# The order of copies and products at the end of two small attentions, and a residual added by an identity product

### What is the reference?

```python
scores = jnp.einsum('bkgld,bksd->bkgls', q, k) * scale
scores = scores + encoder_attention_mask[:, :, None, :, :]
attn = jax.nn.softmax(scores, axis=-1)
out = jnp.einsum('bkgls,bksd->bkgld', attn, v)
out = out.transpose(0, 3, 1, 2, 4).reshape(b, l, H)
out = out @ Wo + bo
x = out + hidden_state
mu = jnp.mean(x, axis=-1, keepdims=True)
var = jnp.var(x, axis=-1, keepdims=True)
return (x - mu) * jax.lax.rsqrt(var + EPS) * gamma + beta
```

### What was edited?

In the last group of each small attention ScalarE copies heads 1 and 3 and VectorE heads 0 and 2. In that group TensorE turns all four heads before it weighs the group ahead of it, and the output product of that step is moved behind the last weighing. In layer 2 the residual is put into the output bank by a product with the identity, ahead of the first output product; mean, variance and normalisation then read the bank, and the addition by VectorE is gone.

```diff
--- before.py
+++ after.py
@@ -212,7 +212,15 @@
                 self.turns.append(("R", self.ends(k - 2)))
             if 0 <= k - 1 < groups:
                 self.turns += [("T", HG * (k - 1) + r) for r in range(HG)]
-        self.by_act = [what == "R" or n % HG < HG // 2 for what, n in self.turns]
+        self.by_act = [what == "R" or n in self.act_turns(n // HG) for what, n in self.turns]
+
+    def act_turns(self, group):
+
+        heads = range(HG * group, HG * (group + 1))
+        return heads[1::2] if group == self.groups - 1 else heads[:HG // 2]
+
+    def dve_turns(self, group):
+        return [n for n in range(HG * group, HG * (group + 1)) if n not in self.act_turns(group)]
 
     def ends(self, group):
 
@@ -819,8 +827,8 @@
                 def weigh(a, i, values_of):
 
                     s, at = small[a.layer], a.chunk(i)
-                    pe.wait_ge(s["turn_act"], a.count(("T", HG * i + 1)))
-                    pe.wait_ge(s["turn_dve"], a.count(("T", HG * i + 3)))
+                    pe.wait_ge(s["turn_act"], a.count(("T", a.act_turns(i)[-1])))
+                    pe.wait_ge(s["turn_dve"], a.count(("T", a.dve_turns(i)[-1])))
                     if i % a.per == 0 and at:
                         pe.wait_ge(s["feat_done"], at)
                     elif a.layer == "2" and i == 0:
@@ -836,8 +844,13 @@
                 def attention_out(a, at, name):
                     s = small[a.layer]
                     loaded(pe, name)
+                    if a.layer == "2" and at == 0:
+
+                        pe.wait_ge(residual, 6)
+                        pe.matmul(xbank[0:SQ, :], ident[0:SQ, 0:SQ], xr[:, :], start=True, stop=False)
                     pe.wait_ge(s["feat_done"], at + 1)
-                    mm = pe.matmul(xbank[0:SQ, :], feature(at), plain(name, at, 0, D), start=(at == 0), stop=(at == C - 1))
+                    mm = pe.matmul(xbank[0:SQ, :], feature(at), plain(name, at, 0, D),
+                                   start=(at == 0 and a.layer == "1"), stop=(at == C - 1))
                     if at == C - 1:
                         mm.then_inc(sum_done, 1)
 
@@ -850,13 +863,18 @@
                         if k - 1 < a.groups:
                             turn_weights(a, HG * (k - 1))
                             turn_weights(a, HG * (k - 1) + 1)
-                        if 0 <= k - 2 < a.groups:
+
+                        last = k == a.groups
+                        if 0 <= k - 2 < a.groups and not last:
                             weigh(a, k - 2, values_of)
                         if k - 1 < a.groups:
                             turn_weights(a, HG * (k - 1) + 2)
                             turn_weights(a, HG * (k - 1) + 3)
-                        if a.ends(k - 3) is not None:
-                            attention_out(a, a.ends(k - 3), name)
+                        if last:
+                            weigh(a, k - 2, values_of)
+                        for group in {a.groups: [], a.groups + 1: [k - 4, k - 3]}.get(k, [k - 3]):
+                            if a.ends(group) is not None:
+                                attention_out(a, a.ends(group), name)
 
                 for i in range(2):
                     latent("1", "Q", i)
@@ -1153,12 +1171,13 @@
                     for k in range(1, a.groups + 2):
                         if a.ends(k - 2) is not None:
                             scales_out(a, a.ends(k - 2))
-                        if k - 1 < a.groups:
-                            weights_out(a, HG * (k - 1))
+                        mine = a.act_turns(k - 1) if k - 1 < a.groups else ()
+                        for n in mine[:1]:
+                            weights_out(a, n)
                         if k < a.groups:
                             weights(a, HG * k)
-                        if k - 1 < a.groups:
-                            weights_out(a, HG * (k - 1) + 1)
+                        for n in mine[1:]:
+                            weights_out(a, n)
                         if k < a.groups:
                             for r in range(1, HG):
                                 weights(a, HG * k + r)
@@ -1464,8 +1483,8 @@
                             if k < a.groups:
                                 maximum(a, HG * k + r, mask, scale)
                         if k - 1 < a.groups:
-                            weights_out(a, HG * (k - 1) + 2)
-                            weights_out(a, HG * (k - 1) + 3)
+                            for n in a.dve_turns(k - 1):
+                                weights_out(a, n)
                         if a.ends(k - 2) is not None:
                             chunk_out(a, a.ends(k - 2))
                         if k - 1 < len(between):
@@ -1522,13 +1541,12 @@
                 nc.vector.tensor_copy(v3[:, 0, :], v3_banks[0][0:KW, :]).then_inc(v3_out, 1)
                 attend(SMALL["2"], mask2[:, :], 1.0, [])
                 dve.wait_ge(sum_done, 2)
-                add_residual(5, y)
-                mean(4, y)
+                mean(4, xbank[0:SQ, :])
                 dve.wait_ge(ln_dev, 5)
                 nc.vector.reciprocal(rstd[:, :], dev[:, :]).then_inc(ln_rstd, 1)
                 dve.wait_ge(ln_rstd, 5)
                 for h in range(2):
-                    nc.vector.tensor_scalar(xn[:, side(h)], y[:, side(h)], mv[:, 0:1], rstd[:, :], ALU.subtract, ALU.mult
+                    nc.vector.tensor_scalar(xn[:, side(h)], xbank[0:SQ, side(h)], mv[:, 0:1], rstd[:, :], ALU.subtract, ALU.mult
                                             ).then_inc(ln_normed if h else ln_half, 1)
                 turn_out(6, *affine_norm)
```

### Where does the old version spend its time?

The page is one execution under the profiler, slowest core; times in us unless marked ns, Lnnn a source line. Parts: engine busy times, 40 slices in busy tenths (PEclk is TensorE's granted clock), DMA queues, the critical chain, the costliest instruction groups (busy, mean ns, idle before and its releaser), DMA issues.

```text
span 417.4 us, 8875 instructions; the slowest of 8 cores (413.9 to 417.4 us)
## 1 busy us (share of the span) xinstructions
PE 402.6 (96%) x3299; PEld 346.7 (83%) x3299; DVE 259.3 (62%) x571; ACT 234.9 (56%) x568; POOL 83.8 (20%) x142
## 2 busy tenths in 40 slices
PE   7998999999999999999999999999999999999997
PEld 6777998999997889998989988987866987666695
DVE  3666775665677665665756655583595576697532
ACT  4455475464576365555553753583585566598510
POOL 1603342331334031332423232000000400100000
PEclk9999999999999999999999999999999999999999
DMA  7998998363463244343343334478640389900000
GB/s 164 232 275 240 252 293 309 128 208 124 149 188 114 103 176 134 144 132 147 80 151 126 114 120 172 125 235 294 266 170 2 124 258 286 310 4 4 0 3 22
DMA packets 15402, 66.52 MB, mean 159 GB/s; under 512 B 1736, under 2 KB 2824, under 8 KB 9088
## 3 DMA queue, kind: packets, MB, share of 16 engines
q1 hardware_dynamic: 10914, 57.98, 43.4%
q10 hardware_dynamic: 4446, 7.97, 7.3%
HBM read 65.72 MB, written 0.23 MB: 158 GB/s over the span
## 4 chain that ended last, share of the span: by engine, by line
PE 84%; DMA 8%; ACT 3%; DVE 2%; issue 1%; SPq 0%; POOL 0%; ACTq 0%; DVEq 0%
PE bank_proj L253 11%; PE bank_proj L255 11%; PE bank_proj L254 11%; DMA raw<-in_block 8%; PE bank_proj L657 6%; PE bank_o L689 5%; PE bank_x L253 4%; PE bank_o L262 4%; PE bank_s L262 4%; PE bank_x L255 3%; PE bank_x L254 3%; PE bank_t L674 2%; PE bank_o L831 2%; PE bank_s L809 2%; PE bank_proj L792 2%; PE bank_t L809 2%
## 5 line engine op out<-in xcount | busy, mean ns | idle before, releaser
L1238 DVE TENSOR_TENSOR piece_low<-raw,piece_high 128x512 fp32r<-128x512 f32 x100 | 71.6, 739 | 14.0 <-ACT piece_high L970 14.0
L1638 POOL TENSOR_SCALAR p<-p,rinv 112x376 f32<-112x376 f32 x32 | 39.2, 1226 | 162.9 <-DVE rinv L1338 162.9
L970 ACT CAST piece_high<-raw 128x512 fp32r<-128x512 f32 x100 | 59.4, 620 | 8.7 <-DMA raw<-in_block 6.4
L253 PE MATMUL bank_proj<-ctxT_high,piece_high 128*128 128x376 f32 (+1 forms) x144 | 48.8, 339 | 2.3 <-DVE piece_low L1238 1.2
L254 PE MATMUL bank_proj<-ctxT_low,piece_high 128*128 128x376 f32 (+1 forms) x144 | 48.3, 335 | 0.0
L255 PE MATMUL bank_proj<-ctxT_high,piece_low 128*128 128x376 f32 (+1 forms) x144 | 48.2, 335 | 0.0
L253 PE MATMUL bank_proj<-vblock_high,ctxT_high 128*126 128x512 f32 (+1 forms) x120 | 46.6, 389 | 1.2 <-DVE vblock_low L1238 1.0
L255 PE MATMUL bank_proj<-vblock_high,ctxT_low 128*126 128x512 f32 (+1 forms) x120 | 45.9, 383 | 0.0
L254 PE MATMUL bank_proj<-vblock_low,ctxT_high 128*126 128x512 f32 (+1 forms) x120 | 45.8, 382 | 0.0
L1008 ACT ACTIVATE kT_high<-bank_proj,cols 128x375 fp32r<-128x375 f32 x32 | 18.3, 572 | 38.8 <-PE bank_proj L255 38.7
L1238 DVE TENSOR_TENSOR vblock_low<-raw,vblock_high 128x512 fp32r<-128x512 f32 x38 | 31.3, 830 | 12.8 <-ACT vblock_high L970 12.8
(11 more groups left out here) (255 smaller groups left out, 860.6 us busy)
## 6 DMA issues: line engine op xcount, KB each, us to landing
raw<-in_block SPq DMA_DIRECT2D x32, 1024.0 KB, 6.6
qraw<-in_qw ACTq DMA_DIRECT2D x29, 256.0 KB, 3.7
raw<-in_m0up SPq DMA_DIRECT2D x4, 1024.0 KB, 5.1
raw<-in_m1up SPq DMA_DIRECT2D x4, 1024.0 KB, 8.2
raw<-in_block SPq DMA_DIRECT2D x8, 256.0 KB, 4.7
row<-in_rows SPq DMA_DIRECT2D x8, 224.0 KB, 11.9
raw<-in_l1q SPq DMA_DIRECT2D x1, 1024.0 KB, 9.3
raw<-in_l1kl SPq DMA_DIRECT2D x1, 1024.0 KB, 6.6
```

The lines of the kernel that those rows point to most:

```text
L253: pe.matmul(out, sh, mh, start=first, stop=False)
L970: nc.scalar.copy(split_piece(u)[0], raw_piece(u)).then_inc(w_high, 1)
L1238: nc.vector.tensor_tensor(low, raw_piece(u), high, ALU.subtract).then_inc(w_split, 1)
L1638: nc.gpsimd.tensor_scalar(p[:, n % 2, 0:SKB], p[:, n % 2, 0:SKB], rinv[:, n % 2:n % 2 + 1], None, ALU.mult).then_inc(p_normed, 1)
```

### How long did it take before?

| | before |
|---|---|
| median of 3 executions | 417.75 us |
| lowest, highest | 417.43 us, 440.91 us |
| the profiled execution's own time | 419.19 us |
| its span, slowest core | 417.4 us |
| TensorE, VectorE, ScalarE, GpSimd busy | 402.6, 259.3, 234.9, 83.8 us |
| chain that ended last: TensorE, DMA, ScalarE, VectorE | 84%, 8%, 3%, 2% |
| granted TensorE clock, all cores | 0.999 to 1.000 |

### What did the forecast say?

TensorE was taken to bound both places. The terms 0.86 + 0.35 + 0.3 - 0.1 = 1.4 us on 417.75, less ScalarE's slack, made about 1.2 us: 418.9 us, range 417.4 to 420.1.

### Faster or slower?

The edit cost 0.67% of the run time.

| | before | changed |
|---|---|---|
| median of 17 executions | 417.67 us | 420.68 us |
| lowest | 417.05 us | 419.24 us |
| ratio, 95% interval | | 1.0067 [1.0051, 1.0084] |
| profiled execution's own time, its span | 419.19, 417.4 us | 421.62, 419.8 us |
| median core of the profiled execution | 415.6 us | 416.9 us |

The changed kernel is slower by 0.5 to 0.8%, which is 2.1 to 3.5 us (3.0 us between the medians). 1.2 us was forecast. Executions in which one half of the chip ran over 1% longer at a lower granted clock, such as the one of 440.91 us, are left out of the ratios.

The account below looks back on a forecast made before the run.

Parts of the forecast that it names:

- The identity product costs 0.86 us where it stands: Layer 2's attention: one more fp32 product of 512 columns, issued where TensorE has no gap to hide it, +0.86 us.
- The dropped addition gives back at most 0.1 us: Layer 2: VectorE's 0.69 us addition lies beside 2.78 us of value products that the turns still await; gain about 0.
- The new order costs 0.35 us in layer 2 and 0.3 us in layer 1: Last groups: late head 0 copy idles TensorE 0.85 us in layer 2, less 0.5 us filled; 0.3 us in layer 1.
- The gain in layer 2: Layer 2's last group: two postponed output products fill the wait for the last chunk's features, about 0.5 us.
- The last weighing starts 0.5 us earlier and the identity product falls into a wait for ScalarE: Strongest opposing case, each attention's end and layer 2: both engines really copy at once, time 417.0 us; no separate chance given.
- Less what ScalarE's slack takes back: Later groups: ScalarE's slack takes back part of the 1.4 us sum, leaving about 1.2 us.

### Why was the prediction wrong?

**The main cause.** The change made TensorE's own path 1.73 us longer on every core, and 0.86 us of it is the identity product. The rest is the new order of copies and products in the last groups, 1.12 us, less 0.27 us that the dropped addition gave back. (With only the identity product in and the addition out, the stages grew by 0.59 us; with only the new order of copies and products, by 1.12 us.) Cores at full clock bear the sum out: their mean was 416.72 us against 415.03 in one measurement and 416.89 against 415.12 in another. With the new order TensorE's clock also fell more often on single cores, for about 3.4 us. The time is that of the slowest core, so this added about 0.7 us more: the slowest core was 2.5 us over the kernel before (418.4 against 415.9 us) where the median core was 1.8 us over (416.9 against 415.1 us).

**The identity product costs 0.86 us where it stands: right.** The pair of groups in layer 2 that holds it grew from 7.34 to 8.20 us. That it is the place that costs was shown by moving it to layer 2's first group, where TensorE waits 0.33 and 0.45 us for ScalarE's copies: the stretch up to the first spread turn kept its 6.50 us, and the other came back to 7.34 us.

**The dropped addition gives back at most 0.1 us: too small.** With only the identity product in and the addition out, the stretch from layer 2's last chunks to the end of the kernel was 30.39 us against 30.66, so it gave back 0.27 us. The step took the last block's value products (12 rows, 2.78 us), which TensorE works through ahead of the turns of the normalised rows, to cover the whole normalisation. They did not quite reach: the turns of the first half came 0.09 us earlier without the addition, and the rest of the kernel behind them, in which the second half is turned, was 0.18 us shorter (19.13 against 19.31 us). That second part was missed. The addition's 0.69 us did not come in full for two reasons. TensorE's value products did stand in front, as forecast. And VectorE's normalisation of the two halves took 1.00 us from the output bank, where it had taken 0.73 us from on-chip memory (the statistics took 0.70 and 0.69 us). The Trainium skill, page "VectorE: DVE Perf Modes", section "Why PSUM operands drop a tier", says that an fp32 operand in the matmul banks keeps VectorE at its basic rate. The trace agrees for the normalisation (1.00 against 0.73 us).

**The new order costs 0.35 us in layer 2 and 0.3 us in layer 1: right in kind, too small in size.** They were 0.54 and 0.58 us, 1.12 against 0.65. VectorE makes the spread reciprocals before it copies head 0 of the last group, and the wait for that head's bank was forecast at 0.85 us in layer 2 and measured 0.89; in layer 1, forecast at 0.3, it measured 0.29. The gain in layer 2 came too: the 0.49 us wait ahead of the last output product, forecast at 0.5, is gone. What was missed there is 0.14 us in the distances between TensorE's rows: a weighing starts 0.38 us after the last turn, where an output product started 0.29 us after it, and the last weighing follows the spread turn at 0.24 us instead of 0.19. In layer 1 the filler was missed. Before, one output product stood between the last two weighings and covered VectorE's scaling of the last but one chunk down to a wait of 0.18 us. Moved behind the last weighing it covers nothing that was uncovered, and TensorE waits 0.24 us. These waits make 0.35 of the 0.58 us (0.29 and 0.06); the other 0.23 us is again in the distances, such as 0.50 us from the last turn to the weighing where the output product followed at 0.38. With the copies alternating but TensorE in its old order, layer 1 took 20.75 us against 21.58: TensorE's order alone costs 0.83 us there, and the alternation of the copies gives 0.25 us. At layer 2's end it is 0.33 us for TensorE's order and 0.21 us for the late copy.

**"The last weighing starts 0.5 us earlier and the identity product falls into a wait for ScalarE": did not happen.** Counted from the last but one spread turn, layer 2's last weighing started 0.21 us later (6.50 against 6.29 us) and layer 1's 0.29 us earlier (4.08 against 4.37 us), and in layer 1 the output product that used to stand in front of it was only put behind it. The identity product was paid in full where it stood.

**"Less what ScalarE's slack takes back": wrong.** 0.2 us were taken off the sum for it, without a row behind them. The next pair of groups behind the identity product kept its length (7.34 us in both kernels), so nothing was taken back there. The sum without this item would have been 1.4 us, and with the terms as measured 1.7 us.

**Not in the prediction at all: the granted clock.** In three measurements of the changed kernel 40 of 216 cores had a mean granted clock below 0.998, against 3 of 172 in the kernel before, which was measured beside it in two of them. Some of the 40 look like long stretches at 0.81, which other traces show on both cores of a pair alike. Short falls of one core show as a difference of 0.003 or more between the mean clocks of a pair: 29 of 120 pairs against 3 of 100, and 2 of 36 where only the copies alternated and TensorE kept its old order. In a measurement in which all kernels had stretches at 0.81 such pairs were 18 of 120 in kernels with TensorE's new order and 6 of 148 in kernels without it. So the falls come with TensorE's new order; with only the identity product in and the addition out such pairs were 1 of 36. What in it brings them is less sure. In two profiled executions the fall came behind the 0.89 us wait in layer 2's last group. The granted clock was 0.50 there, and that core lost 1.5 us. With that wait filled by idle products such pairs were 2 of 36, against 6 of 24 in the changed kernel beside it, and the slowest core (of the four on the half of the chip at full clock) went from 418.5 to 417.7 us, though TensorE did more work. That points to the wait, but the executions are too few to show it. The Trainium skill, page "TensorE: Matmul & The Clock Gate", section "What's actually happening", describes a gate that passes half or all of the clock's pulses by how busy the array has been of late. The levels of 0.50 and 1.00 and the order of wait and fall in these two traces agree. Not every fall is of this kind. In the first profiled execution the slowest core fell 14 us after its start, behind a wait of 2.65 us for a late piece, in a part that the change does not touch. The cause of the falls that are left with the wait filled stays open.

**The range.** 417.4 to 420.1 us was set around the sum of stages of a single core. The stages as measured, 1.73 us, would have put the time at 419.4 us, inside it. The step that failed beyond that is the silent one, that what a single core gains or loses is what the chip does: the falls on single cores had no term. Of the 1.3 us between 419.4 us and the measured 420.68 us, about 0.7 us were seen directly as the lag of the slowest core, in the later measurement where the slowest core rose by 2.5 us and the median core by 1.8. For the rest no cause was shown; in three of the 17 executions of the first measurement a pair of cores also ran at a mean clock of 0.985 to 0.990, which the median hardly sees.

### What carries over to other kernels?

In a stretch where one in-order engine sets the time, an operation moved onto that engine costs its full length, unless it is issued where that engine waits for another one; the same product cost 0.86 us in one place and nothing in another. Before reordering, list for each wait what stands in front of it: moving work ahead of a wait takes its filler away, and behind the last wait it is no filler any more. On a chip whose time is that of the slowest of eight cores, look at the spread and the granted clock of the cores as well as at the stages.

### What did the runs show of the hardware that was not expected?

- Behind two waits of 0.40 us (there before as well) and 0.89 us (new), 0.9 us apart, among short turns, TensorE's granted clock fell to 0.50 in two profiled executions, for about 3.4 us, 1.5 us lost. Most cores passed the same place at 1.00.
- In one measurement the mean granted clock of both the kernel before and its variants was 0.98 to 0.99 on most cores. It is the mean of stretches at 1.00 and at 0.81 (275 to 289 and 338 to 352 us on core 0, with only the identity product in and the addition out), in which products of 512 columns took 0.43 us instead of 0.39. The two cores of a pair had the same stretches, while core 2 stood at 1.00 from 275 to 289 us. The same chip ran the kernel before at 1.00 in a later measurement.
- Outside such falls the stages of one kernel agree across eight cores and several executions within 0.04 us, so that effects of 0.2 us could be read from single profiles where the ratio's interval reached 0.7 us or more to each side.
